# First unit in another order of pieces, weight casts spread over two units, last piece stored in halves

## The chip, the cores and the metric

The kernel runs on the 8 cores of one Trainium2 chip. Each core works on its own 2 of 16 sequences with its own copy of all weights; the cores exchange nothing. The metric is the device time of the slowest core in microseconds.

## The reference

x is [16, 2048, 1024] in float32. One layer, three residual steps:

```python
x = x + 0.5 * ffn(layernorm(x), w_gate, w_up, w_down)
x = x + attn(layernorm(x) * ln_g + ln_b, Wq, bq, Wk, bk, Wv, bv)   # 16 heads of 64, softmax over 2048 keys
x = x + 0.5 * ffn(layernorm(x), w_gate, w_up, w_down)
# ffn(x) = (silu(x @ wg.T) * (x @ wu.T)) @ wd.T, hidden size 3072; the weights are int32, times 1/127
```

## The kernel before, in words

The program is a list of units, each of which takes 512 tokens (the first one 1024) through one matrix step: F units are a feed-forward, Q units the three attention projections. In order: for sequence 0 the F units of tokens 0 to 1023 (here unit 1), 1024 to 1535 (unit 2) and 1536 to 2047 (unit 3), then four Q units; then the F units of sequence 1 with the attention of sequence 0 woven in, and so on. The last four are F units of sequence 1 alone. Every engine runs the same list of ticks (`Unit.ticks`), and what an engine does at a tick is written by hand in `ffn_pe`, `ffn_act`, `ffn_dve`, `ffn_sp` and `ffn_pool`. An engine's order is thus fixed, and semaphores alone bring the engines together. An engine with nothing to wait for runs ahead.

An F unit has three parts. "pro" exists in unit 1 only: LayerNorm of the first four 128-token tiles. "gu" goes over pieces i; a piece is one block of 128 hidden rows (hc) for one half of 512 tokens (th), with 8 gate matmuls (k 0 to 7) and 8 up matmuls (k 8 to 15), all 128x512. `Unit.piece` says which hc and th a piece has: in unit 1 (nth is 2) the order is hc 0 and 1 for th 0, then hc 0 and 1 for th 1, then hc 2 and 3, 48 pieces in all. "dn" is the down projection in pieces of 256 tokens by 256 output columns, 48 matmuls each.

LayerNorm of a 128-token tile is `ln_stats` (VectorE, three instructions), `ln_rstd` (GpSimd), `ln_norm` (VectorE, into the bf16 buffer xntm with two places), `transposes` (8 on TensorE, L402) and `evacuate` (VectorE, one copy of 128x1024 out of PSUM, L417). Unit 1 does this for tiles 0 to 3 in "pro" and for tiles 4 to 7 during pieces 0 and 1 (L629 to L641 on VectorE, L495 on TensorE).

The first unit also makes the bf16 weights. SyncE loads the int32 weights into wint, one slab (256 hidden rows: 1 MB gate, 1 MB up) at a time (`load_int_gu`), and thirds of a quarter of the down weights (`load_int_dn`). VectorE casts them (`convert_gu` L597, `convert_dn` L608) into wgs, wus and wds, two slabs and two quarters, where TensorE reads them, and GpSimd's queue stores the bf16 slabs to wgT, wuT and wdT (`store_gu`, `store_dn`). The load of slab J+1 waits until slab J has been cast out of the single buffer (L724). Slab 1 is cast at piece 2, slab 2 at piece 4, slab 3 at piece 8, and so on every four pieces.

Later F units load bf16 slabs (`next_slab`, `slab_load`, L676 and L677): slab c+1 at the start of slab c, once the slab before c is used up (L689), so a load has two pieces of time. In unit 2 GpSimd's queue loads the 12 blocks of attention weights from float32 into bf16 (a casting load, L849), one every two pieces; in unit 3 SyncE stores them to w16 (L778), waiting once for all 12 (L777).

`residual` adds a down piece (PSUM) to the residual tile rb (VectorE), and GpSimd's queue stores it (`store`, L809). In the last unit the last piece's residual and store come behind the last matmul, and GpSimd waits for all stores (L1358).

Of the kernel before, what the change touches and what calls it, by code (L numbers as in the profile page):

```python
# [46 lines left out]
class Unit:  # L47
# [119 lines left out]
def build_program():  # L167
# [82 lines left out]

    w3 = at("w3", 147456, 12 * 2048, BF16)
# [44 lines left out]
    d_wi = sems("d_wi", 3)  # L296
    s_cv = sems("s_cv", 3)
    d_wb = sems("d_wb", 6)
    d_w = sem("d_w")
    d_w16 = sem("d_w16")  # L300
# [24 lines left out]
    s_xa = sem("s_xa")  # L325
    s_cst = sem("s_cst")
# [55 lines left out]

    def ln_norm(e, t):
        c = t % 4
        if t >= 2:
            e.wait_ge(s_tp, t - 1)
        e.wait_ge(s_rs, t + 1)
        e.tensor_scalar(out=xntm[:, (t % 2) * 1024:(t % 2 + 1) * 1024],
                        in0=xb[:, c * 1024:(c + 1) * 1024],
                        scalar1=mvb[:, c * 2:c * 2 + 1], scalar2=rsb[:, c:c + 1],  # L390
                        op0=ALU.subtract, op1=ALU.mult).then_inc(s_xn, 1)

    def tp_bank(t):
        return bank(psF, t % 2).bitcast(BF16)

    def transposes(e, t):
        e.wait_ge(s_xn, t + 1)
        if t >= 2:
            e.wait_ge(s_ev, t - 1)
        out = tp_bank(t)  # L400
        for dc in range(8):
            inst = e.transpose(out[:, dc * 128:(dc + 1) * 128],  # L402
                               xntm[:, (t % 2) * 1024 + dc * 128:
                                    (t % 2) * 1024 + (dc + 1) * 128], ident[:])
# [34 lines left out]

    def int_slot(c):  # L440


        return 2 if c < 6 else (c - 6) % 3

    def int_use(c):
        if c < 6:
            return c + 1
        return (6 if int_slot(c) == 2 else 12) + (c - 6) // 3 + 1

    def ffn_pe(e, u, pv, nx):  # L450
# [3 lines left out]
        for what, i, k in u.ticks():  # L454
# [3 lines left out]
            elif what == "gu":  # L458
# [21 lines left out]
                if k == 8:  # L480
                    if j >= nb:
# [13 lines left out]
                if u.from_int and i == 1 and k in (3, 9, 15):  # L495
                    transposes(e, u.t0 + 4 + k // 6)
                    if k == 15:
                        transposes(e, u.t0 + 7)
                if u.chain:
                    bound_pe(e, 1 - u.s, i, k)  # L500
            elif what == "dn":
# [25 lines left out]
                out = down_bank(u, R)[:, a * 256:(a + 1) * 256]  # L527
                for hc in (2 * (k % 12), 2 * (k % 12) + 1):
                    if i == 0 and a == 0 and hc == 23:
# [5 lines left out]
                                    start=(hc == 0), stop=(hc == 23))  # L535
                if k == 23:
# [3 lines left out]
    def ffn_act(e, u, pv, nx):  # L540
        for what, i, k in u.ticks():
            if what == "gu" and k == 12:
# [14 lines left out]
    def ffn_dve(e, u, pv, nx):  # L557
# [31 lines left out]

        def convert_gu(J):  # L590
            sl = J % 2
            for w, dst in ((0, wgs), (1, wus)):
                e.wait_ge(d_wi[w], 16 * (J + 1))
                if J >= 2:
                    e.wait_ge(s_u, 2 * u.nth * (J - 1))
# [15 lines left out]
        for what, i, k in u.ticks():  # L611
            if what == "pro":
                if k == 0 and i < 4:
                    ln_stats(e, u.t0 + i)
                if k == 1 and i >= 2:
                    evacuate(e, u.t0 + i - 2)
# [4 lines left out]
            elif what == "gu":  # L621
# [7 lines left out]
                if u.from_int and i < 2:  # L629
                    t = u.t0 + 4 + 2 * i  # L630
                    if k == 0:
                        ln_stats(e, t)
                    if k == 6:
                        ln_norm(e, t)
                        ln_stats(e, t + 1)
                    if k == 12:
                        ln_norm(e, t + 1)
                    if i == 1 and k in (4, 10, 15):
                        evacuate(e, u.t0 + 4 + k // 6)
                        if k == 15:  # L640
                            evacuate(e, u.t0 + 7)  # L641
                if u.from_int and k == 3 and (i == 2 or (i % 4 == 0 and i > 0)):
# [7 lines left out]
            elif what == "dn":  # L650
                if k == 0 and i >= 1:
                    residual(i - 1)
                if k == 1 and i == 0:
# [15 lines left out]
                if k == 23 and i == u.nd - 1:  # L669
# [9 lines left out]
    def ffn_sp(e, u, pv, nx):  # L679
# [40 lines left out]
        def load_int_gu(J):  # L720
            if J >= 12:
                return
            for w, srcw in ((0, wg_d), (1, wu_d)):
                after(e, s_cv[w], J)  # L724
# [14 lines left out]
        for what, i, k in u.ticks():  # L739
            if what == "pro":  # L740
                if i == 0 and k == 0:
# [3 lines left out]
                    e.dma_start(gch[:], g_d.ap()).then_inc(d_cst, 16)  # L745
                    e.dma_start(bch[:], b_d.ap()).then_inc(d_cst, 16)
                    e.dma_start(bqk[:, 0:8], bq_d.ap()).then_inc(d_cst, 16)
                    e.dma_start(bqk[:, 8:16], bk_d.ap()).then_inc(d_cst, 16)
                if k == 3 and 1 <= i <= 4:
                    x_load(e, u.t0 + i + 3)  # L750
                if i == 5 and k == 4:
                    load_int_gu(1)
                    load_int_dn(0)
            elif what == "gu":
# [11 lines left out]
                if u.from_int and k == 4 and (i == 2 or (i % 4 == 0 and i > 0)):  # L766
# [14 lines left out]
            elif what == "dn":  # L781
# [14 lines left out]
                if nx is not None and k == 5 and 1 <= i <= nx.nl:  # L796
                    x_load(e, nx.t0 + i + 3)
            yield

    def ffn_pool(e, u, pv, nx):  # L800
# [26 lines left out]
        for what, i, k in u.ticks():  # L827
            if what == "pro":
                if k == 1 and i < 4:
                    ln_rstd(e, u.t0 + i)  # L830
                if k == 4 and i == 5:
                    store_gu(0)
            elif what == "gu":
                if u.from_int and i < 2 and k in (1, 7):
                    ln_rstd(e, u.t0 + 4 + 2 * i + k // 7)
                if u.from_int and k == 5 and (i == 2 or (i % 4 == 0 and i > 0)):
# [5 lines left out]
                if u.s == 0 and u.ffn == 0 and u.g == 2 and k == 5 and i % 2 == 0:  # L842
                    c = i // 2
                    if c == 0:
                        for w in range(3):
# [4 lines left out]
                                (Wq_d, Wk_d, Wv_d)[c // 4].ap()[c % 4]).then_inc(d_w, 16)  # L850
                if u.chain:
                    bound_pool(e, 1 - u.s, i, k)
            elif what == "dn":
# [9 lines left out]
                if k == 23 and i == u.nd - 1:  # L863
# [394 lines left out]
    with nc.Block("all") as blk:  # L1258
# [62 lines left out]
        def _(e):  # L1321
# [35 lines left out]
            for c in range(4):  # L1357
                e.wait_ge(d_ro[c], 16 * (N_R // 4))  # L1358
# [40 lines left out]
```

## Time and profile before

| | us |
|---|---|
| median of 3 runs | 3048.66 (3047.45 to 3049.29) |
| the profiled execution | 3045.36 |
| its span on the slowest core (core 5) | 3043.7 |
| spans of the 8 cores | 3034.9 to 3043.7 |
| TensorE busy | 2983.7 |
| ScalarE busy | 1392.7 |
| VectorE busy | 1142.9 |
| GpSimd busy | 315.4 |
| DMA over the span | 544.40 MB, 179 GB/s |

All rows are of core 5, the slowest, in one profiled execution. Times are microseconds from the start of the span, unless marked ns. A busy time is a sum over instructions; in a timeline row the first number is the start, the second the duration, and the brackets at the end hold the idle time of the engine before it and what ended this. PE is TensorE, DVE VectorE, ACT ScalarE, POOL GpSimd, SP SyncE; a q behind an engine marks its queue, which issues transfers. L and a number is a line of the kernel.

### The profile page before, as it was taken

The numbers are of one execution on the slowest core, as the hardware profiler recorded it, in microseconds if no ns is written. First come the engines' busy times: TensorE is split into PE (matmuls) and PEld (weight loads), VectorE is DVE, ScalarE is ACT, GpSimd is POOL, SyncE is SP. The second block draws the span as 40 slices with busy tenths as digits, with TensorE's granted clock in tenths as the row PEclk, the third lists the DMA queues.
The fourth block names the chain that finished last, engine by engine and source line by source line (L and its number), as shares of the span: only waits on it lengthen the run. The fifth ranks groups of instructions, "written<-read, shape, count | busy, mean of one in ns | idle before, by whom it ended". The sixth has DMA issues, their size and how long they took to land.

```text
span 3043.7 us, 67320 instructions; the slowest of 8 cores (3034.9 to 3043.7 us)
## 1 busy us (share of the span) xinstructions
PE 2983.7 (98%) x25354; PEld 1675.9 (55%) x25354; DVE 1142.9 (38%) x2112; ACT 1392.7 (46%) x1539; POOL 315.4 (10%) x560
## 2 busy tenths in 40 slices
PE   6999899999999999999999999999999999999999
PEld 3458375654465474564655446547456465647556
DVE  5442133565333433424446543343442431323311
ACT  1110101122777767777732277776777772010110
POOL 1111010100011010010110001101011010101000
PEclk9999999999999999999999999999999999999999
DMA  8977878665345354363565535534436345646554
GB/s 271 304 237 227 199 248 253 220 193 177 109 160 165 122 168 145 121 222 101 172 197 182 178 109 162 167 129 155 156 121 214 110 157 174 235 157 224 177 176 159
DMA packets 168343, 544.40 MB, mean 179 GB/s; under 512 B 18272, under 2 KB 67424, under 8 KB 156256
## 3 DMA queue, kind: packets, MB, share of 16 engines
q1 hardware_dynamic: 146272, 464.59, 47.4%
q0 software_dynamic: 21760, 75.51, 7.2%
q8 instruction: 214, 3.51, 0.5%
q14 instruction: 97, 0.79, 0.1%
HBM read 462.44 MB, written 83.89 MB: 179 GB/s over the span
## 4 chain that ended last, share of the span: by engine, by line
PE 89%; DMA 5%; DVE 2%; issue 2%; ACT 1%; SPq 0%; POOL 0%; DVEq 0%; ACTq 0%; POOLq 0%
PE psF L488 20%; PE psS L488 20%; PE psF L532 11%; PE psV L1193 9%; PE psV L532 9%; PE psS L1176 8%; PE psS L919 7%; PE psV L934 2%; PE psS L934 2%; PE psF L402 1%; DMA wds<-wdT 1%; DMA wus<-wuT 1%; ACT eb L1214 1%; DMA wint<-L_ffn_w_up 1%; DMA x1s<-rb 0%
## 5 line engine op out<-in xcount | busy, mean ns | idle before, releaser
L1214 ACT ACTIVATE eb<-psS,cb 128x1024 bf16<-128x1024 f32 x1024 | 1084.4, 1111 | 364.5 <-PE psS L1176 364.5
L550 ACT ACTIVATE thb<-psS 128x512 f32<-128x512 f32 x192 | 114.7, 597 | 831.6 <-PE psS L488 823.3
L1193 PEld LDWEIGHTS psV<-Vs,eb 128*128 128x128 bf16 x8192 | 341.5, 97 | 269.0 <-issue 188.5
L488 PE MATMUL psF<-xnf,wus 128*128 128x512 bf16 x1536 | 411.4, 379 | 4.6 <-DVE hsb L578 4.3
L488 PE MATMUL psF<-xnf,wgs 128*128 128x512 bf16 x1536 | 411.0, 379 | 1.1 <-DVE gsb L627 0.7
L1193 PE MATMUL psV<-Vs,eb 128*128 128x65 bf16 x8192 | 409.9, 193 | 0.7 <-issue 0.7
L532 PE MATMUL psF<-wds,hsb 128*128 128x256 bf16 x3072 | 396.8, 273 | 0.0
L488 PE MATMUL psS<-xnf,wgs 128*128 128x512 bf16 x1536 | 369.4, 384 | 13.1 <-DMA wus<-wuT 8.7
L488 PE MATMUL psS<-xnf,wus 128*128 128x512 bf16 x1536 | 364.6, 380 | 3.0 <-DVE hsb L578 3.0
L532 PE MATMUL psV<-wds,hsb 128*128 128x256 bf16 x3072 | 340.9, 273 | 3.6 <-DMA wds<-wdT 3.6
L532 PEld LDWEIGHTS psV<-wds,hsb 128*128 128x128 bf16 x3072 | 299.4, 98 | 40.0 <-issue 4.3
L578 DVE TENSOR_TENSOR hsb<-psS,thb 128x512 bf16<-128x512 f32 x192 | 132.5, 691 | 497.9 <-PE psS L488 494.9
L1176 PE MATMUL psS<-qst,kst 64*128 64x512 bf16 x2048 | 311.5, 381 | 4.2 <-ACT eb L1214 4.2
L532 PEld LDWEIGHTS psF<-wds,hsb 128*128 128x128 bf16 x3072 | 275.4, 98 | 35.6 <-issue 8.5
L570 DVE SCALAR_TENSOR_TENSOR thb<-thb,gsb 128x512 f32<-128x512 f32 x192 | 135.1, 704 | 358.8 <-ACT thb L553 358.8
L488 PEld LDWEIGHTS psS<-xnf,wgs 128*128 128x128 bf16 x1536 | 150.9, 99 | 197.6 <-issue 22.9
L488 PEld LDWEIGHTS psS<-xnf,wus 128*128 128x128 bf16 x1536 | 150.8, 98 | 186.9 <-issue 8.2
L627 DVE COPY gsb<-psF 128x512 f32<-128x512 f32 x192 | 132.6, 690 | 179.1 <-PE psF L488 179.0
L488 PEld LDWEIGHTS psF<-xnf,wus 128*128 128x128 bf16 x1536 | 129.0, 98 | 122.8 <-issue 25.2
L488 PEld LDWEIGHTS psF<-xnf,wgs 128*128 128x128 bf16 x1536 | 129.7, 98 | 111.9 <-issue 13.2
L1243 POOL TENSOR_TENSOR xacc<-xacc,ytm 128x256 f32<-128x256 f32 x128 | 90.0, 721 | 971.3 <-DVE ytm L1229 908.8
L1176 PEld LDWEIGHTS psS<-qst,kst 64*128 64x128 bf16 x2048 | 59.3, 94 | 187.3 <-issue 187.2
(89 smaller groups left out, 1902.6 us busy)
## 6 DMA issues: line engine op xcount, KB each, us to landing
wgs<-wgT SPq DMA_DIRECT2D x168, 512.0 KB, 3.9
wus<-wuT SPq DMA_DIRECT2D x168, 512.0 KB, 4.9
wds<-wdT SPq DMA_DIRECT2D x56, 1536.0 KB, 9.6
xb<-L_attn_x SPq DMA_DIRECT2D x32, 512.0 KB, 6.2
rb<-L_attn_x SPq DMA_DIRECT2D x64, 256.0 KB, 7.7
x1s<-rb POOLq DMA_DIRECT2D x64, 256.0 KB, 5.6
xb<-x1s SPq DMA_DIRECT2D x32, 512.0 KB, 6.1
wgs<-w SPq DMA_DIRECT2D x32, 512.0 KB, 5.9
```

The costliest lines, as they stand in the source:

```text
L488: inst = e.matmul(out, w[:, o:o + 128], x[:, dc * G + th * 512: dc * G + (th + 1) * 512], start=(dc == 0), stop=(dc == 7))
L532: inst = e.matmul(out, h[:, o:o + 128], wds[:, (Q % 2) * 6144 + hc * 256: (Q % 2) * 6144 + (hc + 1) * 256], start=(hc == 0), stop=(hc == 23))
L550: e.activation(th, gate_bank(u, j), AF.Silu, scale=QS).then_inc(s_gc, 1)
L570: e.scalar_tensor_tensor(out=t, in0=t, scalar=1.0, in1=gsb[:, sl * 512:(sl + 1) * 512], op0=ALU.add, op1=ALU.mult).then_inc(s_t, 1)
L578: e.tensor_mul(out, up_bank(u, j), t).then_inc(s_h, 1)
L627: e.tensor_copy(gsb[:, (j % 2) * 512:(j % 2 + 1) * 512], gate_bank(u, j)).then_inc(s_gc, 1)
L919: inst = e.matmul(qk_bank(n), w_slot(P)[:, o:o + 128], x[:, k * 512:(k + 1) * 512], start=(k == 0), stop=(k == 7))
L934: inst = e.matmul(v_bank(n), x[:, k * 512 + ti * 128: k * 512 + (ti + 1) * 128], wds[:, ov * 4096 + k * 512: ov * 4096 + (k + 1) * 512], s ...
L1176: inst = e.matmul(bank(psS, 2 * (i % 2) + par), kst[64 * par:64 * par + 64, hp * 2048 + r * 128: hp * 2048 + (r + 1) * 128], qst[64 * par: ...
L1193: inst = e.matmul(bank(psV, par)[:, qt * 65:(qt + 1) * 65], eb[:, (i % NE) * 1024 + par * 512 + qt * 128: (i % NE) * 1024 + par * 512 + (q ...
L1214: e.activation(eb[:, (i % NE) * 1024:(i % NE + 1) * 1024], psS[:, (i % 2) * 1024:(i % 2 + 1) * 1024], AF.Exp, bias=cb8[:, hp:hp + 1], scal ...
L1243: e.tensor_tensor(x, x, y.rearrange("p (q c) -> p q c", q=4), op=ALU.add).then_inc(s_xa, 1)
```

## The change

In the first unit, pieces 0 to 7 go over hc 0 to 3 (two slabs) for the first 512 tokens and then for the second. A normalised tile has a place of its own for each of four tiles (xnt4), and tiles 2 and 3 of each four are transposed into two other PSUM banks. ScalarE copies all transposes of the unit out of PSUM. Tiles 4 to 7 get their statistics during pieces 1 to 3, are transposed together behind piece 3 and copied then. Slab 1 of the int32 weights is loaded at once into a buffer of its own (wint1) and cast by ScalarE behind the first Silu; slab 2 is loaded at piece 0 and cast by VectorE at piece 6, slab 3 at piece 8. TensorE waits for an up slab only ahead of the up matmuls. The four small constant loads move from the start to piece 12, the stores of slabs 0 and 1 to pieces 3 and 4. The 12 casting loads come every third piece, 8 in unit 2 and 4 in unit 3, and SyncE waits for the Wv ones apart. The last down piece of the kernel is added and stored in two halves of 128 tokens; its second half sums in another PSUM bank, and the two stores are issued by SyncE.

```diff
 def piece(self, i):
+        if i < 8:
+            return i % 4, i // 4
         return 2 * (i // 4) + i % 2, (i // 2) % 2
...
+    def normal(t):
+        if t < 8:
+            return xnt4[:, (t % 4) * 1024:(t % 4 + 1) * 1024]
+        return xntm[:, (t % 2) * 1024:(t % 2 + 1) * 1024]
...
     def tp_bank(t):
+        if t < 8 and t % 4 >= 2:
+            return bank(psV, t % 2).bitcast(BF16)
         return bank(psF, t % 2).bitcast(BF16)
...
     def evacuate(e, t):
         e.wait_ge(s_tp, t + 1)
+        if u.from_int:
+            e.activation(
+                x[:].rearrange("p (a t) -> p a t", a=8)[:, :, l * 128:(l + 1) * 128],
+                tp_bank(t).rearrange("p (a t) -> p a t", a=8), AF.Copy).then_inc(s_ev, 1)
+            return
...
     def ffn_pe(e, u, pv, nx):
                             e.wait_ge(s_cv[0], J + 1)
-                            e.wait_ge(s_cv[1], J + 1)
...
                 if k == 8:
+                    if u.from_int and hc % 2 == 0 and th == 0:
+                        e.wait_ge(s_cv[1], J + 1)
...
-                if u.from_int and i == 1 and k in (3, 9, 15):
-                    transposes(e, u.t0 + 4 + k // 6)
-                    if k == 15:
-                        transposes(e, u.t0 + 7)
+                if u.from_int and i == 3 and k == 15:
+                    for l in range(4, 8):
+                        transposes(e, u.t0 + l)
...
+                if nx is None and i == u.nd - 1 and k == 11:
+                    inst.then_inc(s_dnl, 1)
...
     def ffn_act(e, u, pv, nx):
+            if u.from_int and what == "pro" and k == 8 and 1 <= i <= 4:
+                evacuate(e, u.t0 + i - 1)
+            if u.from_int and what == "gu" and k == 13 and i == 0:
+                for w, dst in ((0, wgs), (1, wus)):
+                    e.wait_ge(d_wi1[w], 16)
+                    e.wait_ge(s_cv[w], 1)
+                    e.activation(dst[:, 2048:4096], wint1[:, w * 2048:(w + 1) * 2048],
+                                 AF.Copy).then_inc(s_cv[w], 1)
+            if u.from_int and what == "gu" and k == 13 and i == 3:
+                for l in range(4, 8):
+                    evacuate(e, u.t0 + l)
...
     def ffn_dve(e, u, pv, nx):
+        def last_residual(a):
+            R = N_R - 1
+            sl = R % 4
+            r = rb[:, sl * 512 + a * 256: sl * 512 + (a + 1) * 256]
+            if a == 0:
+                e.wait_ge(s_dnl, 1)
+                e.wait_ge(d_r[sl], 16 * (R // 4 + 1))
+            else:
+                e.wait_ge(s_dn, R + 1)
+            e.scalar_tensor_tensor(out=r, in0=down_half(u, R, a), in1=r,
+                                   scalar=C_TANH if u.shared else C_SILU,
+                                   op0=ALU.mult, op1=ALU.add).then_inc(s_dol, 1)
...
-                if k == 1 and i >= 2:
-                    evacuate(e, u.t0 + i - 2)
...
+                if u.from_int and k == 3 and 1 <= i <= 3:
+                    ln_stats(e, u.t0 + 3 + i + i // 3)
+                if u.from_int and i == 2 and k == 5:
+                    ln_norm(e, u.t0 + 4)
+                    ln_stats(e, u.t0 + 6)
+                    ln_norm(e, u.t0 + 5)
+                if u.from_int and i == 3 and k == 5:
+                    ln_norm(e, u.t0 + 6)
+                    ln_norm(e, u.t0 + 7)
-                if u.from_int and k == 3 and (i == 2 or (i % 4 == 0 and i > 0)):
+                if u.from_int and k == 3 and i == 6:
+                    convert_gu(2)
+                    convert_dn(0)
+                if u.from_int and k == 3 and i % 4 == 0 and i >= 8:
...
     def ffn_sp(e, u, pv, nx):
+                if J == 1:
+                    e.dma_start(wint1[:, w * 2048:(w + 1) * 2048], srcw.ap()[J]
+                                ).then_inc(d_wi1[w], 16)
+                    continue
...
                     load_int_gu(0)
+                    load_int_gu(1)
...
+                if u.from_int and i == 0 and k == 4:
+                    load_int_gu(2)
+                if u.from_int and i == 4 and k == 4:
+                    load_int_dn(0)
+                if u.from_int and i == 6 and k == 4:
+                    load_int_gu(3)
+                    load_int_dn(1)
...
                     if i == 0:
-                        e.wait_ge(d_w, 16 * 12)
+                        e.wait_ge(d_w, 16 * 8)
+                    if c == 8:
+                        e.wait_ge(d_wvc, 16 * 4)
...
+                if nx is None and k == 23 and i == u.nd - 1:
+                    R = N_R - 1
+                    r0, c0 = u.row + (u.tp - 1) * 256, 768
+                    for a in range(2):
+                        o = (R % 4) * 512 + a * 256
+                        e.wait_ge(s_dol, a + 1)
+                        e.dma_start(target(u)[r0 + a * 128: r0 + (a + 1) * 128, c0:c0 + 256],
+                                    rb[:, o:o + 256]).then_inc(d_rol, 16)
+                    e.wait_ge(d_rol, 32)
...
     def ffn_pool(e, u, pv, nx):
+                if u.from_int and k == 5 and i in (3, 4):
+                    store_gu(i - 3)
+                if u.from_int and k == 5 and i == 6:
+                    store_gu(2)
+                    store_dn(0)
...
-                if u.s == 0 and u.ffn == 0 and u.g == 2 and k == 5 and i % 2 == 0:
-                    c = i // 2
+                cast = u.s == 0 and u.ffn == 0 and (u.g == 2 or (u.g == 3 and i < 12))
+                if cast and k == 5 and i % 3 == 0:
+                    c = i // 3 + (8 if u.g == 3 else 0)
```

## Rows read from the trace of the kernel before

**Rows 1.** The page, part 1: busy time, share of the span, instructions.

```profile
PE 2983.7 (98%) x25354; PEld 1675.9 (55%) x25354; DVE 1142.9 (38%) x2112; ACT 1392.7 (46%) x1539; POOL 315.4 (10%) x560
```

**Rows 2.** Waits of TensorE, whole span: in total, times, longest.

```profile
PE psS L488 <- DMA wus<-wuT: 8.7, 5, 4.3
```

**Rows 3.** Timeline of 0 to 54 us.

```profile
10.79 0.70 DVE L368 BATCH_NORM_STATS2 bnb<-xb 128x6 f32<-128x512 f32 x1 [1.12 <-DMA xb<-L_attn_x]
...
20.65 0.69 DVE L417 COPY xnf<-psF 128x1024 bf16<-128x1024 bf16 x1 [1.37 <-PE psF L402]
...
23.86 3.57 PE L488 MATMUL psS<-xnf,wgs 128*128 128x512 bf16 x8 [3.32 <-DVE wus L597]
...
34.32 0.69 DVE L368 BATCH_NORM_STATS2 bnb<-xb 128x6 f32<-128x512 f32 x1
...
35.77 0.21 DVE L373 BATCH_NORM_AGGREGATE mvb<-bnb 128x2 f32<-128x12 f32 x1 [0.17 <-DVE bnb L369]
...
37.54 0.81 DVE L388 TENSOR_SCALAR xntm<-xb,mvb,rsb 128x1024 bf16<-128x1024 f32 x1 [0.98 <-POOL rsb L380]
...
40.67 3.57 PE L488 MATMUL psS<-xnf,wgs 128*128 128x512 bf16 x8 [1.05 <-DVE xnf L417]
...
49.41 1.89 PE L488 MATMUL psS<-xnf,wgs 128*128 128x512 bf16 x8
...
52.87 1.89 PE L488 MATMUL psS<-xnf,wgs 128*128 128x512 bf16 x8
```

**Rows 4.** Windows, core 5; the last three columns: granted clock, DMA share, GB/s.

```profile
37.50:45.00 7.50, 5.34 (x20) 2.38 (x21) 4.97 (x6) 0.60 (x1) 1.25 (x2) 0.54 0.02 9
67.50:100.00 32.50, 32.50 (x152) 14.78 (x151) 10.17 (x12) 5.38 (x9) 2.89 (x6) 1.00 1.00 323
```

**Rows 5.** Groups of ScalarE by line and form, whole span.

```profile
L1214 ACT ACTIVATE eb<-psS,cb 128x1024 bf16<-128x1024 f32 x1024 | 1084.4, 1111 | 364.5 <-PE psS L1176 364.5
...
L550 ACT ACTIVATE thb<-psS 128x512 f32<-128x512 f32 x192 | 114.7, 597 | 831.6 <-PE psS L488 823.3 <-DVE hsb L578 8.3
...
L550 ACT ACT_TABLE_LOAD x2 | 2.6, 1283 | 35.5 <-PE psS L488 35.5
```

**Rows 6.** DMA issues at 2.92, 3.40 and 43.36 us; us to landing last.

```profile
wint<-L_ffn_w_gate SPq DMA_DIRECT2D x1, 1024.0 KB, 12.0
...
wint<-L_ffn_w_up SPq DMA_DIRECT2D x1, 1024.0 KB, 14.9
...
wint<-L_ffn_w_up SPq DMA_DIRECT2D x1, 1024.0 KB, 12.2
```

**Rows 7.** Line L725, gate and up loads of int32, 0 to 120 us.

```profile
DMA to landing us min/median/max: 6.8/10.7/18.5
```

**Rows 8.** Timeline around 100 us.

```profile
100.86 1.23 DVE L597 CAST wus<-wint 128x2048 bf16<-128x2048 int32 x1 [3.74 <-DMA wint<-L_ffn_w_up]
...
102.83 1.89 PE L488 MATMUL psS<-xnf,wus 128*128 128x512 bf16 x8 [2.39 <-DVE hsb L578]
```

**Rows 9.** Windows, core 5: the 24 pieces of unit 2.

```profile
290.85:386.68 95.83, 87.68 (x387) 38.33 (x384) 16.61 (x24) 14.33 (x24) 7.14 (x13) 0.95 0.79 191
```

**Rows 10.** DMA queues and issues, 291 to 387 us (unit 2).

```profile
q0 software_dynamic: 1695, 6.16, 36.2%
...
wus<-wuT SPq DMA_DIRECT2D x11, 512.0 KB, 6.5
```

**Rows 11.** DMA issues, 430 to 513 us (unit 3).

```profile
wus<-wuT SPq DMA_DIRECT2D x10, 512.0 KB, 5.9
```

**Rows 12.** Timeline of the end, 3030 us to the end.

```profile
3036.49 0.69 DVE L586 SCALAR_TENSOR_TENSOR rb<-psV,rb 128x512 f32<-128x512 f32 x1 [4.55 <-PE psV L532]
3037.75 0.73 POOL L809 DMA_DIRECT2D out<-rb  x1 [4.51 <-DVE rb L586]
```

**Rows 13.** DMA issues, 3037 us to the end.

```profile
out<-rb POOLq DMA_DIRECT2D x1, 256.0 KB, 2.6
```

**Rows 14.** Line L1065, SyncE's stores of 128 KB (qs), whole span.

```profile
DMA to landing us min/median/max: 1.7/4.9/10.6
```

More of the change, by code:

```diff
@@ L299, in build_program @@
     d_w = sem("d_w")
+    d_wvc = sem("d_wvc")
     d_w16 = sem("d_w16")
@@ L325, in build_program @@
     s_xa = sem("s_xa")
+    s_dnl = sem("s_dnl")
+    s_dol = sem("s_dol")
+    d_rol = sem("d_rol")
     s_cst = sem("s_cst")
@@ L397, in transposes @@
         e.wait_ge(s_xn, t + 1)
-        if t >= 2:
+        if t >= 8:
             e.wait_ge(s_ev, t - 1)
+        elif t >= 4:
+            e.wait_ge(s_ev, t - 3)
         out = tp_bank(t)
@@ L438, in down_bank, with down_half @@
         return bank(psF, R % 2) if u.shared else bank(psV, R % 2)
+    def down_half(u, R, a):
+        if R == N_R - 1 and a == 1:
+            return bank(psS, 0)[:, 0:256]
+        return down_bank(u, R)[:, a * 256:(a + 1) * 256]
     def int_slot(c):
@@ L447, in int_use @@
             return c + 1
-        return (6 if int_slot(c) == 2 else 12) + (c - 6) // 3 + 1
+        return (6 if int_slot(c) == 2 else 11) + (c - 6) // 3 + 1
     def ffn_pe(e, u, pv, nx):
@@ L526, in ffn_pe @@
                 a = k // 12
-                out = down_bank(u, R)[:, a * 256:(a + 1) * 256]
+                out = down_half(u, R, a)
                 for hc in (2 * (k % 12), 2 * (k % 12) + 1):
@@ L592, in convert_gu @@
             for w, dst in ((0, wgs), (1, wus)):
-                e.wait_ge(d_wi[w], 16 * (J + 1))
+                e.wait_ge(d_wi[w], 16 * max(J, 1))
                 if J >= 2:
-                    e.wait_ge(s_u, 2 * u.nth * (J - 1))
+                    e.wait_ge(s_cv[w], J)
+                    e.wait_ge(s_u, 6 if J == 2 else 2 * u.nth * (J - 1))
                     e.wait_ge(d_wb[2 * w + sl], 16 * (J // 2))
@@ L652, in ffn_dve @@
                     residual(i - 1)
+                if nx is None and i == u.nd - 1 and k == 12:
+                    last_residual(0)
+                if nx is None and i == u.nd - 1 and k == 23:
+                    last_residual(1)
                 if k == 1 and i == 0:
@@ L668, in ffn_dve @@
                         evacuate(e, nx.t0 + i - 1)
-                if k == 23 and i == u.nd - 1:
+                if k == 23 and i == u.nd - 1 and nx is not None:
                     residual(i)
@@ L723, in load_int_gu @@
             for w, srcw in ((0, wg_d), (1, wu_d)):
-                after(e, s_cv[w], J)
+                if J == 1:
+                    e.dma_start(wint1[:, w * 2048:(w + 1) * 2048], srcw.ap()[J]
+                                ).then_inc(d_wi1[w], 16)
+                    continue
+                if J >= 2:
+                    e.wait_ge(s_cv[w], 1 if J == 2 else J)
                 e.dma_start(wint[:, w * 2048:(w + 1) * 2048], srcw.ap()[J]).then_inc(d_wi[w], 16)
@@ L765, in ffn_sp @@
                     x_load(e, u.t0 + i)
-                if u.from_int and k == 4 and (i == 2 or (i % 4 == 0 and i > 0)):
+                if u.from_int and i == 0 and k == 4:
[5 more added lines that the diff above has]
+                    load_int_dn(1)
+                if u.from_int and i == 12 and k == 1:
+                    e.dma_start(gch[:], g_d.ap()).then_inc(d_cst, 16)
+                    e.dma_start(bch[:], b_d.ap()).then_inc(d_cst, 16)
+                    e.dma_start(bqk[:, 0:8], bq_d.ap()).then_inc(d_cst, 16)
+                    e.dma_start(bqk[:, 8:16], bk_d.ap()).then_inc(d_cst, 16)
+                if u.from_int and k == 4 and i % 4 == 0 and i >= 8:
                     load_int_gu(c + 2)
@@ L849, in ffn_pool @@
                     e.dma_start(w3[:, c * 2048:(c + 1) * 2048],
-                                (Wq_d, Wk_d, Wv_d)[c // 4].ap()[c % 4]).then_inc(d_w, 16)
+                                (Wq_d, Wk_d, Wv_d)[c // 4].ap()[c % 4]
+                                ).then_inc(d_w if c < 8 else d_wvc, 16)
                 if u.chain:
@@ L862, in ffn_pool @@
                     ln_rstd(e, nx.t0 + i)
-                if k == 23 and i == u.nd - 1:
+                if k == 23 and i == u.nd - 1 and nx is not None:
                     store(i)
```

44 lines of the change are left out of this document (14 added, 30 removed).

## The prediction

> **What bounds the kernel now.** I read the page's first part, then the list of waits of TensorE, and then the timeline at the three places that this list points to. TensorE is busy for 2983.7 of 3043.7 us [rows 1], so time can only come from the gaps in front of its matmuls, or from work after the last one. The longest wait of the list on a transfer is for the slab loads of the feed-forward units: 8.7 us in 5 waits, the longest 4.3 [rows 2]. The timeline of the start [rows 3] shows the rest: the first projection starts at 23.86 us, and after two pieces the third starts at 40.67 us. A piece (8 gate and 8 up matmuls) takes 3.46 us when nothing disturbs it (49.41 to 52.87), so two pieces fill 6.9 of those 16.8 us. VectorE is the reason: in the prologue it does statistics, normalisation, copies out of PSUM (20.65) and the first two weight casts, and after the first pieces it repeats this for four more tiles while TensorE has nothing else with weights. Behind this start lies a second limit. The DMA engines are idle from 37.5 to 45 us (share 0.02, 9 GB/s) and then full (share 1.00 from 67.5 to 100 us) [rows 4], since one unit streams all int32 weights and stores them as bf16.
>
> **Change 1, the start.** (a) Copies out of PSUM leave VectorE, and the first projection waits for the gate cast only. Third x tile in at 10.79 us as now; statistics of a tile cost 34.32 to 35.98, about 1.5 us, with a normalisation 0.8 us behind. Without three 0.69 us copies between, the fourth normalisation ends near 16.8; its transposes and a copy on ScalarE follow. The copy has no row: the nearest are 1.11 us (128x1024, exponent) on ScalarE and 0.69 us on VectorE [rows 3, 5]; I take 1.1, as engine and size match, and keep 0.7 to 1.3. The gate weights land at 2.9 + 12.0 = 14.9 us and the up weights at 3.4 + 14.9 = 18.3 [rows 6], so the casts (1.2 us each) are no later than the copy. The first projection starts at about 19.3 instead of 23.86: 4.5 us gained.
>
> (b) Four pieces of 512 tokens instead of two come before the second half of the tokens. The first costs 5.2 us with its gate half at the low clock as now (3.57 us for 8 matmuls [rows 3], where undisturbed halves start half a piece, 1.73, apart), so they end at 19.3 + 5.2 + 3 x 3.46 = 34.9. Slab 1 comes through its own buffer and is cast by ScalarE. Its 2 MB stand behind 4 MB and land near 25; a 2048-column cast has no row on ScalarE; from 0.60 us at 512 and 1.11 at 1024 columns [rows 5] I extrapolate 2.1 us, bounds 1.2 (VectorE's cast) and 2.5. Both are done at 28.7; gate 1 is wanted at 28 (piece 3), up 1 at 29.7: hidden, with about 1 us to spare. If this cover goes, piece 3 slips one for one. But the second Silu is queued behind both casts and ends at 29.3, VectorE's second product stands behind it, and the statistics of tiles 5 to 7 behind that: 3 x 1.5 + 3 x 0.75 + 0.6, then tile 7's trip through GpSimd (1.77 us from aggregate to normalisation, 35.77 to 37.54 [rows 3]): the last normalisation ends near 38.8, its transposes near 39.8, ScalarE's copy near 41.0. Piece 5 starts there. Today piece 3 starts at 40.67, also after an idle stretch and at the low level of the clock (1.2 of 2.4 GHz; mean granted clock 0.54 between 37.5 and 45 us [rows 4]); I charge the same low-clock half again. So the gain becomes 2 x 3.46 - 0.3 = 6.6 us.
>
> (c) Some of this is given back by DMA. Slab 2 is now cast after piece 6 (near 50.6), which starts slab 3's loads at 52 and 53; its cast stands two pieces later, where it had four. Up loads of this phase take 12.2 us after such a pause [rows 6]: landed at 65.3, cast 66.5, product 67.1, against the 65.3 when TensorE wants it: 1.9 us of a new wait (bounds 0 and 8, the latter with the 18.5 us of the longest load [rows 7]). From there full engines decide: today the up load of slab 5 ends at 100.86 and costs 2.39 us at 102.83 [rows 8]. All bytes in front of it stay the same, only the idle stretch of 7 us [rows 4] shrinks to some 4 us, as loads and stores issued by 52 us (13 MB) end near 49. So this point comes 3 us earlier by bytes, not 6.6. Four constant loads of 4 KB move to this phase, costing SyncE under 3 us of issue that nobody awaits. **Change 1: 3.0 us**, bounds 0 and 7 (7: DMA nowhere last).
>
> The rule that speaks of ScalarE's mix: [rows 5] show two table loads for Silu in the whole kernel, 1.28 us each, and none between Silu and the Identity activations of the Q units. The Trainium skill (ScalarE: Activation LUTs, Table sets) has cheap functions such as copy in every set, so Copy between Silus costs no load, and the trace agrees for Identity. Were it otherwise, two loads of 1.28 us would stand in front of Silu 2 and the last copy, some 1.3 us on piece 5, which is inside the bounds above.
>
> **Change 2, the casts of the attention weights.** Unit 2 (tokens 1024 to 1535) takes 95.83 us for 24 pieces [rows 9], against 24 x 3.46 = 83.0: 12.8 us lost. Some 8 are waits for slabs, the largest 4.3 [rows 2], and the rest is the low clock after them (behind such a wait 8 matmuls take 3.57 instead of 1.89 us, as at 40.67 [rows 3]). Each slab load is issued 6.9 us before it is wanted, beside a casting load; GpSimd's queue takes 36.2% of the engines' time, 34.7 us for 12 casting loads and one store of half the size, near 2.8 us each; up slabs land in 6.5 us at the median [rows 10]. Spread to every third piece, half of the casting loads fall between two slab loads and only 8 are in this unit. Three late slabs I expect to become one or two short ones: the worst stands where two residual loads join slab and cast; one cast less in flight takes 2.8 of its 4.3 us, and one more low-clock half may follow. I take 3.5 us left of 12.8 (bounds 1 and 8). In unit 3 the four other casting loads meet slab loads and bf16 stores, where the up slab takes 5.9 us without them [rows 11]. The margin there is about 1 us, and a casting load adds up to 2.8: two or three of five slabs late by 1 to 1.5 us, plus half a low-clock start: 3.8 us (bounds 0 and 9). GpSimd and SyncE wait for nothing new; the third wait of SyncE, for the Wv casts, stands 7 pieces after the last cast and costs nothing; if that cover is gone, slab loads queue behind it. **Change 2: 12.8 - 3.5 - 3.8 = 5.5 us**, bounds 1 and 11.
>
> **Change 3, the end.** After the last matmul come 0.69 us of VectorE (3036.49), GpSimd's issue at 3037.75 and 2.6 us to landing, 3040.35; then 3.35 us to the end of the span in which no instruction has a row [rows 12, 13]. Afterwards: half the width in about 0.4 us (between 0.35 and 0.69), issue 0.1 us later, landing of 128 KB between 1.7 (the shortest of SyncE's stores of that size [rows 14]) and 2.6; with little else in flight I take 2.0. That ends at 3039.0: **1.4 us**, bounds 0.7 and 1.7, and up to 1.5 more if the closing 3.35 us hang on GpSimd's queue. The first half is stored 2.6 us earlier beside matmuls and costs nothing, or 0.35 us if SyncE still issues it. The Trainium skill (DMA: Bandwidth & Descriptors, Issuing engines are not separate DMA queues) holds that another issuing engine saves only the issue, which speaks against part of this: by it landing stays 2.6, and change 3 gives 0.8. No row here separates queue and size.
>
> **Sum.** 3.0 + 5.5 + 1.4 = 9.9 us off the profiled 3045.4 us (span 3043.7 and 1.7 around it), which stands 3.3 under the median of 3048.66. Off the median: 3038.8, rounded 3038.5.
>
> **Rivals.** (A) The forecast, 0.62; its own range is 3033 to 3044. (B) DMA is never last: product 8's wait stays small, slab 5 is early, and the thinned casts hide: 7 + 11 + 2 = 20 us, 3028.7. For it: unit 3 has slack today [rows 11]. Against: share 1.00 [rows 4]. Chance 0.19. (C) Waits only move: the start is given back by full DMA engines (0.5), unit 3 loses as much as unit 2 gains (1), end 1: 3046. For it: the up cast of slab 5 is already late [rows 8]; unit 3's margin is 1 us. Chance 0.15. It is also what comes if piece 5 still waits for the tiles. (D) Slower: the three up loads of slabs 3 to 5 form a chain, each issued only after the last is cast. If each takes the longest 18.5 us, they land at 71.6, 91.3, 111.0 and the product of slab 5 is 10 us later than today's 102.83; with 5.5 and 1.4 off that is 3052, and 3057 with change 2 at its low bound. It decides once such a load takes over 15 us on average. Against: the median of these loads is 10.7 [rows 7]. Chance 0.04.
>
> **How the numbers follow.** A measurement of this kernel tells apart about 0.2%, 6 us. Of A nearly all is beyond it (3042.6), B all, C little: faster 0.58 + 0.19 + 0.02 = 0.79; same 0.04 + 0.13 + 0.01 = 0.18; slower 0.03. The range goes from 3030, which leaves out half of B, to 3046, which leaves out half of C and D: 0.2 in all.
>
> **What the profile would show.** First projection at 19 to 20 us, third piece with no wait, fifth near 41 behind DVE normalisation and ACT copies; DVE waiting for the up load near 61 to 65 us; the up cast of slab 5 still behind DMA at 97 to 98. Unit 2 about 86.5 us long and unit 3 about 3.5 us longer than now. Last DMA on SP, landed 2.7 us after the last matmul. The prediction fails if slab 5's cast does not wait (then B), if unit 3 loses over 9 us, or if the closing stretch changes with the queue.

## The result, and the profile after

The changed kernel has a median of 3041.45 us against 3048.66 (20 executions of each), a ratio of 0.9977 with a 95% interval of 0.9969 to 0.9985: 7.2 us less, where some 10 were forecast. Its profiled execution has a span of 3039.7 us on its slowest core, core 0, from which the rows below are unless they say otherwise; the spans of the 8 cores go from 3028.3 to 3039.7. In many executions some cores ran at a lower granted clock: the two medians include them (3040.84 and 3048.23 without them), the ratio and all run times below do not, and of a profile with such cores the others are read, or a stretch in which the clock was not yet lower. Where a number is called a mean, it is one over the cores.

**The start.** The timeline (the first number is the start in us, the second the duration):

```profile
10.64 1.28 ACT L439 ACT_TABLE_LOAD   x1 [10.64 <-PE psF L425]
...
16.80 1.02 ACT L439 ACTIVATE xnf<-psV 128x1024 bf16<-128x1024 bf16 x1 [0.69 <-PE psV L425]
17.48 1.23 DVE L659 CAST wus<-wint 128x2048 bf16<-128x2048 int32 x1 [0.81 <-DMA wint<-L_ffn_w_up]
...
17.96 3.55 PE L522 MATMUL psS<-xnf,wgs 128*128 128x512 bf16 x8 [1.27 <-ACT xnf L439]
...
22.11 1.90 ACT L584 ACTIVATE wgs<-wint 128x2048 bf16<-128x2048 int32 x1
...
24.28 1.91 ACT L584 ACTIVATE wus<-wint 128x2048 bf16<-128x2048 int32 x1 [0.27 <-DMA wint<-L_ffn_w_up]
...
36.96 0.81 DVE L407 TENSOR_SCALAR xnt<-xb,mvb,rsb 128x1024 bf16<-128x1024 f32 x1 [0.91 <-POOL rsb L391]
...
38.79 1.02 ACT L439 ACTIVATE xnf<-psV 128x1024 bf16<-128x1024 bf16 x1 [0.68 <-PE psV L425]
...
40.44 3.19 PE L522 MATMUL psS<-xnf,wgs 128*128 128x512 bf16 x7 [1.75 <-ACT xnf L439]
```

The first projection starts at 17.96 us, and piece 5 at 40.44, where the kernel before had its third piece [rows 3]. So TensorE is two pieces ahead at this point. The cores differ: on the mean the first projection starts at 18.8 us against 23.3 before, 4.5 earlier, and piece 5 at 41.1 against 40.0 for the third piece before. Two pieces less 1.1 us are a gain of 5.8 us.

**Then the int32 slabs.** The windows of the transfers (columns: us, busy time and count of PE, PEld, DVE, ACT and POOL, granted clock, DMA share, GB/s), to be held against [rows 4]:

```profile
37.50:45.00 7.50, 5.23 (x19) 2.22 (x21) 0.87 (x2) 2.23 (x3) 2.00 (x4) 0.56 0.82 313
45.00:50.00 5.00, 5.00 (x24) 2.26 (x23) 0.91 (x2) 0.60 (x1) 0.00 (x0) 0.97 0.01 2
50.00:55.00 5.00, 4.95 (x24) 2.29 (x24) 4.49 (x5) 0.64 (x2) 1.98 (x3) 1.00 0.45 92
55.00:67.50 12.50, 11.38 (x53) 5.03 (x53) 4.34 (x5) 2.35 (x4) 1.07 (x2) 1.00 0.98 323
67.50:100.00 32.50, 28.32 (x122) 12.22 (x121) 9.85 (x11) 4.18 (x7) 2.32 (x4) 0.95 1.01 308
```

The timeline of VectorE's casts and SyncE's queue, from the cast of slab 2 to that of slab 5:

```profile
51.53 1.22 DVE L659 CAST wus<-wint 128x2048 bf16<-128x2048 int32 x1
...
52.82 0.33 SPq L793 DMA_DIRECT2D wint<-L_ffn_w_up  x1
...
64.31 1.23 DVE L659 CAST wus<-wint 128x2048 bf16<-128x2048 int32 x1 [3.47 <-DMA wint<-L_ffn_w_up]
...
65.61 0.33 SPq L793 DMA_DIRECT2D wint<-L_ffn_w_up  x1
66.03 2.42 SPq L372 DMA_DIRECT2D xb<-L_attn_x  x4
...
79.40 1.23 DVE L659 CAST wus<-wint 128x2048 bf16<-128x2048 int32 x1 [3.43 <-DMA wint<-L_ffn_w_up]
...
80.70 0.33 SPq L793 DMA_DIRECT2D wint<-L_ffn_w_up  x1
...
98.94 1.23 DVE L659 CAST wus<-wint 128x2048 bf16<-128x2048 int32 x1 [3.09 <-DMA wint<-L_ffn_w_up]
```

And TensorE's own timeline behind these casts:

```profile
66.29 1.89 PE L522 MATMUL psS<-xnf,wus 128*128 128x512 bf16 x8 [1.07 <-DVE hsb L625]
...
82.51 3.31 PE L522 MATMUL psS<-xnf,wus 128*128 128x512 bf16 x8 [2.25 <-DVE hsb L625]
...
100.91 1.89 PE L522 MATMUL psS<-xnf,wus 128*128 128x512 bf16 x8 [2.74 <-DVE hsb L625]
```

The transfers stop, with a share of 0.01 between 45 and 50 us, and the next loads are issued at 51.7 (gate) and 52.8 (up). Then every up load is issued right behind the cast of the one before it (79.40, load 80.70), and the next cast waits for it (98.94). TensorE waits at slabs 3, 4 and 5, each time with "DVE hsb" as the releaser: VectorE's product stands behind the cast that waits for the DMA.

How these waits lie on the other cores decides the sum. Worked out from the timeline of every core from 45 us to the end of unit 1's down part, TensorE's waits over 0.25 us add up to 0.4, 0.4, 0.4, 0.7, 0.4, 3.4, 1.7 and 1.6 us in the kernel before (cores 0 to 7, mean 1.1) and to 6.4, 5.1, 9.8, 8.4, 8.8, 8.2, 10.6 and 7.6 us in the changed one (mean 8.1). The longest, 6.92, is at slab 5 of core 4. The 7.0 us of added waits take the whole gain of the start, and low-clock halves come on top, as the 3.31 us at 82.51 where 1.89 is usual.

| mean over the cores, us | before | changed |
|---|---|---|
| first matmul of unit 2 | 288.4 | 291.2 |
| unit 2, gate and up pieces | 96.5 | 85.7 |
| unit 3, gate and up pieces | 84.0 | 88.9 |
| last matmul to end of span (cores 5 and 0) | 7.4 | 2.6 |

By this table the changes give +2.8, -10.8, +4.9 and -4.8, together -7.9 us. The mean of the eight spans fell by 6.4 (3039.9 to 3033.5), so the rest of the kernel took some 1.5 us more, which no row here explains; the time itself goes by the slowest core.

**The end.** The timeline of the last microseconds, and from the list of DMA issues the last row:

```profile
3034.67 0.42 DVE L647 SCALAR_TENSOR_TENSOR rb<-psV,rb 128x256 f32<-128x256 f32 x1 [1.93 <-PE psV L565]
3035.17 2.90 SPq L880 DMA_DIRECT2D out<-rb  x2
3037.22 0.42 DVE L647 SCALAR_TENSOR_TENSOR rb<-psS,rb 128x256 f32<-128x256 f32 x1 [2.13 <-PE psS L565]
```

```profile
out<-rb SPq DMA_DIRECT2D x2, 128.0 KB, 1.7
```

The last half is added by 3037.64; with 1.7 us to land that is 3039.4, and the span ends at 3039.7. The closing stretch, 3.35 us before [rows 12, 13], is now 0.3.

### The profile page after: what moved, and what is told of

The parts are those of the page before. It is cut to its first block, busy times and chain, and to the rows that moved or that the text cites. A ratio compares the mean times of both kernels' runs of the same rounds, so it can differ in the third digit from the quotient of the medians.

```text
span 3039.7 us, 67054 instructions; the slowest of 8 cores (3028.3 to 3039.7 us)
## 1 busy us (share of the span) xinstructions
PE 2972.6 (98%) x25068; PEld 1676.5 (55%) x25354; DVE 1135.4 (37%) x2103; ACT 1404.7 (46%) x1549; POOL 316.8 (10%) x559
## 4 chain that ended last, share of the span: by engine, by line
PE 88%; DMA 5%; issue 2%; DVE 2%; ACT 1%; SPq 0%; DVEq 0%; ACTq 0%; POOL 0%; POOLq 0%
PE psF L522 19%; PE psS L522 18%; PE psF L565 11%; PE psV L565 10%; PE psV L1285 9%; PE psS L1268 8%; PE psS L1011 7%; PE psS L1026 2%; PE psV L1026 2%; DMA wint<-L_ffn_w_up 2%; DMA wus<-wuT 2%; PE psF L425 1%; ACT eb L1306 1%; DMA wds<-wdT 1%; DMA xb<-L_attn_x 1%
## 5 line engine op out<-in xcount | busy, mean ns | idle before, releaser
L522 PE MATMUL psF<-xnf,wus 128*128 128x512 bf16 x1466 | 394.9, 379 | 10.7 <-DVE hsb L625 6.8
L522 PE MATMUL psF<-xnf,wgs 128*128 128x512 bf16 x1430 | 386.2, 379 | 5.9
L522 PEld LDWEIGHTS psF<-xnf,wgs 128*128 128x128 bf16 x1536 | 129.7, 98 | 111.2 <-issue 12.5
```

What stands on the lines that cost most here:

```text
L522: inst = e.matmul(out, w[:, o:o + 128], x[:, dc * G + th * 512: dc * G + (th + 1) * 512], start=(dc == 0), stop=(dc == 7))
```

## Experiments

All kernels of one group (1 to 4, 5 to 8, 9 to 11, and 12 by itself) ran beside the kernel before on the same chip. Unit columns are means over the cores.

**1 to 4: the three changes apart.** Each of the first three kernels is the kernel before with one of the changes alone (its part of the diff shown above); the fourth has changes 2 and 3.

> The kernel before with change 1 alone (first unit, slabs, constants). Theory 1 (change 1 costs: in the changed kernel unit 2 starts at 291.2 us on the mean of the cores, 2.8 us later than before, through three waits behind the loads of slabs 3, 4 and 5): the time rises by 1 to 5 us over the kernel before, and unit 2 starts at 290 to 293. Rival (change 1 gains, and the late start of unit 2 comes from another part): the time falls by 3 us.

> The kernel before with change 2 alone (casting loads every third piece). Theory 1 (in the changed kernel unit 2 is 10.8 us shorter and unit 3 is 4.7 us longer on the mean of the cores): 5 to 7 us less than before, unit 2 at 84 to 88 us, unit 3 at 86 to 92. Rival (the gain comes from unit 1's other timing in front of these units): under 3 us.

> The kernel before with change 3 alone (last piece in halves, stored by SyncE). Theory 1 (the stretch from the last matmul to the end of the span shrinks from 7.4 to 2.6 us): 4.7 us less than before. Rival (only the span shrinks, the time around it grows, since the close is waited for anyway): 1.4 us less.

> The kernel before with changes 2 and 3, without change 1. Theory 1 (the parts add, and change 1 costs about 3 us): 10 to 12 us less than before, so 3 to 4 us faster than the changed kernel. Rival (change 1 gains 3 us, as was predicted): 3 us slower than the changed kernel, about 4 us less than before.

| kernel | run times, us | unit 2 starts | unit 2 | unit 3 |
|---|---|---|---|---|
| before, this chip | 3043.7 to 3053.3, median 3048.0 | 288.4 | 96.5 | 84.0 |
| change 1 alone | 3050.4, 3051.9, 3052.5 | 291.7 | 97.4 | 83.9 |
| change 2 alone | 3038.4 to 3049.5, median 3040.6 | 288.2 | 87.1 | 87.9 |
| change 3 alone | 3040.1, 3042.2 | 287.8 | 96.0 | 83.7 |
| changes 2 and 3 | 3032.7 to 3039.9, median 3035.8 | 287.7 | 85.8 | 90.7 |

Change 1 alone brings a later unit 2, by 3.3 us on the mean, although its first projection starts 4.8 us earlier (18.5 against 23.3). The median of its three run times is 3.9 us above that of the kernel before; as these three lie within the other's range, the time alone would not show the loss. The kernel without change 1 is 12.2 us under the kernel before. The changed kernel is 7.2 under it, measured on another chip; so change 1 costs some 5 us by this comparison.

**5: issue earlier.** Odd slabs 3, 5 and 7 go through wint1, the buffer that is idle after slab 1, so the loads of slabs 3 to 8 are issued one slab earlier, and a load of down weights goes with them.

```diff
-                if J == 1:
+                if J >= 2:
+                    e.wait_ge(s_cv[w], J - 1 if J <= 8 else J)
+                if J % 2 == 1 and J < 8:
...
-                    load_int_gu(c + 2)
+                    if c != 6:
+                        load_int_gu(c + 3 if c < 6 else c + 2)
```

> The changed kernel, with slabs 3, 5 and 7 through the buffer of slab 1, so that a slab's loads are issued one slab earlier (slab 3 near 26 us instead of 52). Theory 1 (the three waits of the first unit come from loads that are issued too late: the DMA engines are idle from 44.5 to 53 us and each load waits for the cast before it): no idle stretch at 45 us, the waits at slabs 3 and 4 go, the one at slab 5 is under 1 us, and unit 2 starts 5 to 8 us earlier, at 283 to 286 us on the mean of the cores. Rival (bytes: the engines are full up to slab 5 whatever the order, and 2 MB more stand in front): unit 2 starts within 2 us of the changed kernel's 291.2.

Run times 3029.7, 3031.1 and 3031.9 us. Windows of core 7:

```profile
45.00:50.00 5.00, 5.00 (x25) 2.29 (x24) 0.73 (x2) 0.77 (x2) 0.00 (x0) 1.00 0.88 358
...
67.50:100.00 32.50, 32.50 (x153) 14.70 (x151) 13.23 (x16) 5.37 (x9) 3.23 (x5) 1.00 0.94 319
```

The DMA engines work up to 50 us, where they had stopped at 45, and stand idle for 2.5 us only (share 0.01 from 50 to 52.5). TensorE has no gap from 67.5 to 100 us (32.50 of 32.50, where the changed kernel has 28.32). At 319 GB/s against 308 the rate is nearly the same: what had been missing was an issue in time.

The packets show what the earlier issue does. The up load of slab 5 landed at 97.4 us on the mean before, with 27.5 to 28.4 MB moved by the core since its start, and at 99.4 in the changed kernel, with 27.8 to 28.4 MB. Here it landed between 76.3 and 81.3 us, with 23.8 to 24.1 MB. So two things came together: a shorter idle stretch, and some 4 MB that now move behind this slab and not in front of it. No run takes them apart. One wait is left, at slab 6 (2.04 us on core 7, 4.45 on core 6, 5.22 on core 3, none on core 2), and unit 2 starts at 285.5, the mean of these four cores.

**6 and 9: the x tiles.** Four x tiles of 512 KB are issued in a burst at pieces 8 to 11 (66.03 above). The sixth kernel moves them and the constants behind the int32 loads that matter, to pieces 32 to 36; the ninth puts one behind every second slab.

```diff
-                if u.from_int and k == 8 and 8 <= i < 12:
-                    x_load(e, u.t0 + i)
+                if u.from_int and k == 8 and 32 <= i < 36:
+                    x_load(e, u.t0 + i - 24)
...
+                if u.from_int and k == 8 and i in (10, 18, 26, 34):
+                    x_load(e, u.t0 + 8 + (i - 10) // 8)
```

> As the kernel with two buffers, and the loads of x tiles 8 to 11 (2 MB) and of the four constants moved from pieces 8 to 12 to pieces 32 to 36, out of the full stretch. Theory 1 (lateness of issue): no more than 1 us earlier than with two buffers alone. Rival (bytes in front of slab 5 decide: 2 MB at 320 GB/s are 6.5 us): unit 2 starts 3 to 6 us earlier than with two buffers alone, and without waits near 283.

The sixth runs in 3030.6, 3033.5 and 3037.5 us and starts unit 2 at 285.1, no earlier than the fifth. Its timeline shows why:

```profile
175.74 1.23 DVE L664 CAST wgs<-wint 128x2048 bf16<-128x2048 int32 x1 [7.13 <-DMA wint<-L_ffn_w_gate]
```

```profile
180.58 3.57 PE L522 MATMUL psS<-xnf,wus 128*128 128x512 bf16 x8 [4.14 <-DVE hsb L625]
```

The wait went to where the burst went. Slab 6, with 2 MB less in front of it, is no longer late: its up load landed at 84.9 to 91.0 us, where the fifth kernel had 99.3 to 106.6. So bytes in front of a slab do count, and this experiment does not exclude them as a cause. But slab 11, now loaded beside the burst, took 15 to 22 us from issue to landing and made seven of eight cores wait 2.1 to 4.6 us; in the fifth kernel, where the x tiles had long landed, it took 9 to 11 us and nobody waited. (The expectation of experiment 9 calls it slab 10.)

> The changed kernel with two buffers, and the loads of x tiles 8 to 11 at pieces 10, 18, 26 and 34 in place of four together. Theory (what is left of the first unit's waits is the burst of 2 MB, which delayed slab 6 at 105 us in one kernel and slab 10 at 175 us in the other): no wait of TensorE in the first unit over 1 us after piece 5, unit 2 starts at 281 us on the mean of the undisturbed cores, 4 us earlier than with two buffers alone. Rival (slabs are late because the engines are full, wherever x stands): a wait of 2 us or more stays and unit 2 starts at 284 or later.

The ninth ran in 3028.4 to 3037.1 us, median 3029.8. Unit 2 starts at 280.1 to 282.1 on all 8 cores, mean 281.2, and no core has a slab wait over 0.25 us in unit 1. That is 7.2 us earlier than in the kernel before: the 5.8 us of the start, and the 1.1 us of waits that the kernel before had in unit 1 itself.

**7: casts at odd pieces.** In the kernel before, all 12 casting loads stay in unit 2, each one piece later.

```diff
-                if u.s == 0 and u.ffn == 0 and u.g == 2 and k == 5 and i % 2 == 0:
+                if u.s == 0 and u.ffn == 0 and u.g == 2 and k == 5 and i % 2 == 1:
```

> The kernel before with all 12 casting loads in unit 2 as before, but issued at odd pieces, between the slab loads, not with them. Theory 1 (the count of casting loads in a unit decides; their number here is that of before): unit 2 stays at 93 to 99 us. Rival (only the coincidence with a slab load costs): unit 2 near 85 us and unit 3 at 84 as before, so faster than with change 2 alone.

Run times 3038.5 and 3040.0 us, against 3040.6 for change 2 alone: no difference that two runs could show. On cores 0 to 5 unit 2 takes 88.5 and unit 3 85.4, together 173.9, against 180.5 before and 175.0 with change 2 alone. The waits of TensorE in unit 2 on core 0 (sum, times, longest), in the kernel before, in this one and in the changed one:

```profile
PE psS L488 <- DMA wus<-wuT: 10.5, 3, 4.3
```

```profile
PE psS L488 <- DMA wus<-wuT: 5.2, 5, 2.0
```

```profile
PE psS L522 <- DMA wus<-wuT: 5.4, 3, 4.7
```

So the same 12 loads cost this core half as much waiting when each lies between two slab loads.

**8: the end by queue or by size.** The last piece is stored whole, 256 KB, but by SyncE.

```diff
+                if nx is None and k == 23 and i == u.nd - 1:
...
+                    e.wait_ge(s_do, R + 1)
+                    e.dma_start(target(u)[r0:r0 + 256, c0:c0 + 256].rearrange(
...
-                if k == 23 and i == u.nd - 1:
+                if k == 23 and i == u.nd - 1 and nx is not None:
```

> The kernel before, with the last store in one piece of 256 KB, but issued by SyncE. Theory 1 (the closing 3.35 us hang on GpSimd's queue): from the last matmul to the end of the span about 3.5 us instead of 7.4, under 1 us more than with halves. Rival (size and halves matter, the close is fixed): 6.5 us or more.

It ran once, so its stretches are read and not its time. The timeline of core 0, whose span is 3038.3 us, and the rows of its two queues' last stores:

```profile
3035.14 0.69 DVE L587 SCALAR_TENSOR_TENSOR rb<-psV,rb 128x512 f32<-128x512 f32 x1 [4.55 <-PE psV L533]
3035.90 0.38 SPq L803 DMA_DIRECT2D out<-rb  x1
```

```profile
out<-rb POOLq DMA_DIRECT2D x2, 256.0 KB, 2.6
out<-rb SPq DMA_DIRECT2D x1, 256.0 KB, 2.1
```

It lands at 3038.0 and the span ends 0.3 us later. At equal size SyncE's store lands 0.5 us sooner, and the closing stretch goes with the engine that stores, not with the halves: 3.4 us from last matmul to end on all eight cores, against 7.4 by GpSimd and 2.6 with halves.

**10 and 12: where else the casts can lie.** The tenth is the ninth with 7 casting loads in the down part of unit 1 and 5 in unit 2; the twelfth is the ninth with all 12 at odd pieces of unit 2.

```diff
+                if u.s == 0 and u.ffn == 0 and u.g == 2 and k == 5 and i % 4 == 1 and i < 20:
+                    c = i // 4
...
+                if u.from_int and k == 8 and 2 <= i < 16 and i % 2 == 0:
+                    c = 5 + (i - 2) // 2
```

> As the kernel with spread x tiles, but 7 of the 12 casting loads stand in the down projection of unit 1 (where the DMA share is 0.5 to 0.9), 5 at odd pieces of unit 2, and none in unit 3. Theory (a casting load costs only where a slab load has no margin): unit 2 at 83 to 86 us, unit 3 at 84 as in the kernel before, unit 1 no longer; 4 to 6 us faster than with spread x tiles alone. Rival (a cast costs the same in whatever unit it stands): the down projection of unit 1 grows from 86 to 90 us and the gain is under 2 us.

> As the kernel with spread x tiles, but with all 12 casting loads in unit 2 at odd pieces. Theory (the coincidence with a slab load costs, not the number in a unit: units 2 and 3 took 88.5 and 85.4 us, 173.9 together, in the kernel before with this order): units 2 and 3 together 173 to 175 us, within 2 us of the kernel with spread x tiles (175.5 together). Rival (with the engines otherwise ahead, 12 casting loads in one unit crowd the slabs): over 178 us together.

The tenth is slower than the ninth: 3030.2 to 3039.6 us, median 3036.2. The down part of unit 1 grows from 86.2 to between 94.7 and 96.8 us, more than the expectation's rival had allowed. The timeline of core 0:

```profile
246.56 5.40 PE L564 MATMUL psV<-wds,hsb 128*128 128x256 bf16 x48 [2.83 <-DVE rb L632]
...
262.50 27.70 PE L564 MATMUL psV<-wds,hsb 128*128 128x256 bf16 x239 [4.60 <-DVE rb L632]
```

There the casting loads delay residual tiles, on which the releasing of PSUM banks depends: on core 0 the median landing of rb from L_attn_x goes from 5.9 us in the ninth kernel to 11.1. The twelfth has run times from 3026.1 to 3030.5 us, median 3027.2 of six; on cores 0 to 3 unit 2 takes 90.1 and unit 3 83.3, together 173.4, where the ninth's means are 87.4 and 88.3. The two kernels' run times overlap; all of both lie under those of the changed kernel.

**11: the changed kernel again**, beside the ninth and tenth.

> The changed kernel as it is, on the chip of the two others: it stands 7 us under the kernel before by the first comparison. If the first unit's waits are what two buffers take away, the kernel with spread x tiles is 10 to 14 us under this one in undisturbed runs; by the rival (noise of cores and runs) under 5.

Its run times are 3039.8 to 3044.9 us, median 3042.3. The ninth is thus 12.5 us under it on the same chip.

## Why the prediction was right in size and wrong in a step

The forecast was 3038.5 in a range of 3030 to 3046, and 3041.45 came. The sum hid two errors of opposite sign: change 1 came out 5.8 us worse than forecast, change 3 some 3.4 better. That they nearly cancel is luck, and so is a part of the small miss.

- **(a), (b), the start: right.** The first projection came at 18.8 on the mean for a forecast 19.3 (the copy took 1.02 us, and the table load lay at 10.64, before anything waited for it), piece 5 at 41.1 for 41.0. The two casts on ScalarE took 1.90 us, not the extrapolated 2.1, and hid. The number of table loads in the kernel is 3 before and 3 now, none of them between Silu and Copy. The Trainium skill (ScalarE: Activation LUTs, Table sets) holds that copy is in every set; the trace agrees.
- **(c), what the DMA gives back: wrong, and the step that failed is "this point comes 3 us earlier by bytes".** It was argued that full engines decide from slab 3 on, so the time of slab 5 follows from bytes and from an idle stretch that shrinks from 7 to 4 us. The bytes in front of slab 5 were the same, as reckoned: 28 MB before and after. But the idle stretch did not shrink: the loads issued by then were done by 45 us, where 49 was reckoned (313 GB/s in the window before, at a share of 0.82), and the next is issued at 52 as forecast. So slab 5 landed 2.0 us later on the mean (97.4 to 99.4), and not 3 earlier, while TensorE wanted it 5.8 us sooner. Behind the idle stretch every up load waits for the cast of the one before it in the single buffer. The three of slabs 3 to 5 took 11.5, 13.8 and 18.2 us from issue to the cast (52.82 to 64.31, 65.61 to 79.40, 80.70 to 98.94), each with some 1.3 us more until the next issue, where four pieces give 13.8. Change 1 gave +2.8 us for a forecast of -3.0. Experiment 5 shows that the late issue is the cause: the same loads issued earlier, and these waits are gone. Whether it acts through the idle stretch or through what moves in front of slab 5 stays open. Experiments 6 and 9 show that the place of the x tiles decides the waits that were left: once they are spread, no slab is waited for in unit 1. In its order of events this was rival D, the chain; it was priced with 18.5 us for each load and held to decide from an average of 15 us, but at an average of 14.5 us core 0 already waited 6.4 us in this unit. The step also failed on the evidence: the late cast of slab 5 [rows 8] was read on core 5, where the wait was 2.39 us. Four of the other cores had no such wait there, and three had 0.3, 1.0 and 1.3 us, so on most cores the loads were not last before the change.
- **Change 2, the casts: right in size, half right in its mechanism.** 12.8 us of loss in unit 2 were to become 3.5 on core 5; the mean of unit 2 fell from 96.5 to 85.7, against 83.0 without waits, so 2.7 are left. Unit 3 lost 4.9 for 3.8. The net is -5.9 for -5.5; alone (experiment 2) it is -9.4 and +3.9, which is the forecast. The forecast gave credit both to fewer casting loads in the unit and to their lying between slab loads. Experiment 7 keeps all 12, moves each by one piece, and the loss of unit 2 falls from 13.5 to 5.5 us, with the same net gain as change 2: the phase against the slab loads is the greater part.
- **Change 3, the end: right in direction, mis-sized.** The term was 1.4 us, and 4.8 came. Its parts: the last addition 0.42 for 0.69, the way from addition to issue some 0.5 us less, landing 1.7 for 2.6, and the closing 3.35 us, kept as fixed in the sum, which became 0.3. It stood in the text as "up to 1.5 more" and was worth 3.0, and a closing stretch that changes with the queue was named as a sign that the prediction fails: for this term it does. The Trainium skill (DMA: Bandwidth & Descriptors, Issuing engines are not separate DMA queues) says that starting transfers from several engines at once saves only the time of the issue, as all run on the same 16 DMA engines; the prediction took this over to one store moved from GpSimd to SyncE. By this experiment 8 would save some 0.5 us, and 4.0 were measured with the size unchanged (7.4 to 3.4). For a store in the middle of the kernel no run here tests it; for the last act of the program it does not hold.
- **The sum** is 3048.66 - 9.9 = 3038.8; it was written as 3038.5.

**What stays open.** The two parts of what experiment 5 changes, as said. Changes 2 and 3 without change 1 run 12 us under the kernel before, where the means of units and end give some 9; the slowest core's time is not the mean's, and these 3 us are not explained. The closing stretch can belong to the store through GpSimd's queue or to GpSimd's own wait for it as the program's last act; these were not tried apart. The ninth kernel's unit 3 still loses 4.3 us against 84.0; the twelfth, whose unit 3 has no casting loads, does not.

## What to carry to other kernels

Moving compute forward helps only as far as the loads behind it are issued earlier too: follow each buffer from its cast to its next load, and compare the load's own duration with the time between two uses, on all cores and not on the slowest alone. A share of 1.00 says that a stretch is full, not that its bytes had to come in this order; if an idle stretch lies ahead of it, a second buffer may bring the awaited load forward at the same rate. Spread bursts, and place background transfers between the loads that somebody waits for, before asking how many there are. And look at what stands behind the last transfer of the program: it may be longer than the transfer.

## What the runs showed of the hardware that was not expected

After a last store by GpSimd's queue the span runs on for 3.35 us behind the landing [rows 12, 13]; after one by SyncE's queue of the same 256 KB for 0.3 us, and it lands in 2.1 us for 2.6. ScalarE casts 128x2048 int32 to bf16 in 1.90 us, VectorE in 1.22. The cost of a casting load depends on its neighbours: with 12 of them beside the slab loads unit 2 is 13.5 us longer than its 24 undisturbed pieces (83.0), with the same 12 between the slab loads 5.5 (experiment 7), and 7 of them lengthen unit 1's down part by 8.5 to 10.6 us (experiment 10).
